# Score-bank ninth job, earlier layer-norm roots and a GpSimd add of squared query halves in a one-core transformer kernel

## The chip, the cores and the metric

The kernel runs on one core of a Trainium2 chip. The metric is the device time of one execution in microseconds (us); lower is better. A core has five engines that run their own instruction streams side by side and wait for each other by semaphores: TensorE (PE: matmuls, and the weight loads that feed them, PEld), VectorE (DVE), ScalarE (ACT), GpSimd (POOL) and SyncE (SP, which here only issues DMAs).

## The reference

The program computes two blocks on x (8 batches of 256 tokens, 256 features). Only the first attention is touched by the change:

```
x = x + tanh(g_xattn[0]) * L0_xattn(layernorm(x), ctx, ...)   # 16 heads of 128, 4 KV heads, rotary, RMS norm of q and k
x = x + tanh(g_ffn[0])   * L0_ffn(layernorm(x), ...)
x = x + tanh(g_xattn[1]) * L1_xattn(layernorm(x), ctx, ...)
x = x + tanh(g_ffn[1])   * L1_ffn(layernorm(x), ...)
```

In L0_xattn each query head is divided by the root of the mean of its squares over 128 features (RMS norm, `rms_norm` in the reference) and keys likewise; a query sees 64 context keys and the causal part of 256 own keys, so scores are 256 rows by 320 keys for each head.

## The kernel before

Layer 0's attention is written as a software pipeline over 64 pairs of heads (8 batches of 8 pairs). A Python loop over `slot` (from -6 to 67) is repeated in the block of every engine, and what an engine does in a slot is written out by hand; that is the order in which it works. In slot n the stages stand at different pairs:

- PE: `attend(n-3)` (13 matmuls, L1652, into bank bV), `project(n+6)` (12 matmuls, queries into bank bQ), `scores(n+1)` (16 matmuls, into pS for an even pair and pP for an odd one), the first job of the slot, `sums(n+6)` (L1636), `mix_heads(n-4)` (12 matmuls into bM), then the slot's other jobs. Slots below -5 or above the last pair leave out what doesn't exist.
- ACT: `exps(n)` (L451), `out_hi` (L461), `square(n+6)` (L435: bQ squared into sq), `query_hi(n+5)` (L441), `probs_hi(n)` (L469), and the high half of each job.
- DVE: the low half of each job, `out_lo` (L839), `rope(n+6)` (L801, L802), `inverse(n)` (L809, L810), `max_bias(n+1)` (L819, L822), `query_sums(n+6)` (L784: reads the sums out of PSUM), `probs_lo(n)` (L831).
- POOL: it first waits for the slot's turn (`p_lo`), then `query_lo(n+5)` (L1494), `query_sum(n+6)` (L1498, the rotary add), and the Newton steps of the inverse roots (`newton`, twelve small instructions, L1460 to L1463) and the additions and scalings of keys (L1470, L1478, L1483) in certain slots.

Values are kept as sums of two f16 halves ("hi" and "lo"), so each product is three matmuls (L255 to L257).

"Jobs" prepare the keys, values and transposed tokens of the next batch, one or two in a slot (`jobs`). Nearly all go through one PSUM bank, bR: PE fills it, ACT reads the high half out (`job_hi`), DVE the low half (`job_lo`) and counts `job_free`, and only then may PE fill it again. In this text a slot's position is n mod 8. Position 6 has two jobs: `key_turns(b,1)` and, in six of the eight batches, a further one, called the ninth here (`ctx_keys` in batches 1, 3 and 5 of the numbering b, `ctx_turns` in 2, 4 and 6; b is the batch that is prepared). PE comes to the ninth after `mix_heads`.

The sums of squares of a query head are a matmul on PE: for each of two tiles of 128 tokens, two halves of 64 features (`ab`) of sq are loaded as f32 weights and multiplied by the 128x2 selector hsel, the second accumulated on the first (4 matmuls in the code, two passes each in the trace, hence x8). PE's next `project` waits until DVE has read them (`ssq_read`).

Layer-norm statistics of the next batch's tokens are taken by DVE at position 4 (L769 to L779), their inverse roots by POOL at position 5, and applied by DVE at position 6 (`norm_tokens`, L872).

Of the kernel before, what the change touches and what calls it, by code (L numbers as in the profile page):

```python
# [18 lines left out]
P = 128  # L19
# [37 lines left out]
def flamingo_layers(nc, x_in, ctxT_in, gates_in, consts, w0, out):  # L57

    ctx = ExitStack()
    with ctx:  # L60
# [53 lines left out]
        def w1(name, k):  # L114
# [131 lines left out]
            wk_in wv_in rope_ready ln_guess wu_hi wu_lo wd_hi wd_lo ident_in rope_in wq_hi wq_lo wkv_hi wkv_lo  # L246
            wo_hi wo_lo wg_hi wg_lo ln_ready job_mm job_hi job_free k_sum k_guess k_scaled kc_scaled q_add
            q_guess rq_ready p_hi p_lo pt_even pt_odd q_even q_odd va_even va_odd""".split()
        s = {n: sem(n) for n in names}
# [26 lines left out]
        def jobs(slot):  # L276
# [9 lines left out]
            if b >= B:  # L286
# [5 lines left out]
                    [("tokens", b + 1)] if b + 1 < B else []][i]  # L292

        def job_bank(job):

            early = job in (("ctx_keys", 0), ("values", (0, 1)), ("key_turns", (0, 0)))
            return bV if early else bR

        JOB = {job: n for n, job in enumerate(j for slot in range(FIRST, LAST) for j in jobs(slot))}

        def q_bank(m):
# [3 lines left out]
        def freed_before(job):  # L305

            return max((k + 1 for other, k in JOB.items() if k < JOB[job] and job_bank(other) is job_bank(job)), default=0)
        KEY_JOBS = [job for job in JOB if job[0] in ("keys", "ctx_keys")]

# [95 lines left out]
        def _(act):  # L405
# [106 lines left out]
            for slot in range(FIRST, LAST):  # L512
                n, m = slot, slot + LAG
                now, before = jobs(slot), jobs(slot - 1)[1:]
                if 0 <= n < PAIRS:
                    exps(n, (0, 1))
                if 0 <= n - 3 < PAIRS:
                    out_hi(n - 3)
                for job in before:
                    job_hi(job)  # L520
                if 0 <= n < PAIRS:
# [160 lines left out]
        def _(dve):  # L682
# [250 lines left out]
            for slot in range(FIRST, LAST):  # L933
# [29 lines left out]
                if 1 <= b < B - 1:  # L963
                    if i == 4:
                        at = (b + 1) * NT
                        if b == 1:
                            dve.wait_ge(s["x_rest_in"], 16)
                        layer_stats(at, at + NT)
                        layer_values(at, at + NT)
                        guess(lnr[:, at:at + NT], lnv[:, at:at + NT]).then_inc(s["ln_guess"], 1)  # L970
# [477 lines left out]
        def _(pool):  # L1448
# [43 lines left out]
            def query_lo(m):  # L1492
                pool.wait_ge(s["q_hi"], m + 1)
                pool.tensor_tensor(qh[:, m % 2, 1], qa[:, m % 2], qh[:, m % 2, 0], ALU.subtract).then_inc(s["q_lo"], 1)  # L1494

            def query_sum(m):
                pool.wait_ge(s["q_rope"], m + 1)
# [10 lines left out]
            for slot in range(FIRST, LAST):  # L1508
# [22 lines left out]
                if 1 <= b < B and i == 4:  # L1531
                    scale_keys(b, 1)
                if m < PAIRS:
                    query_sum(m)
                if m % 4 == 3 and LAG <= m < PAIRS:
                    query_scales(m // 4)
                if 1 <= b < B:
                    if i == 3:
                        key_scales(b)
                    if i == 5 and b + 1 < B:  # L1540
                        at = (b + 1) * NT
# [34 lines left out]
        def _(pe):  # L1576
# [38 lines left out]
            def scores(n):  # L1615
# [4 lines left out]
                if n >= 2:  # L1620
                    pe.wait_ge(s["exp_done"], n - 1)
                g = (n % HP) // 2
                for t in range(NT):
# [8 lines left out]
            def sums(m):  # L1632
                pe.wait_ge(s["q_rope"], m + 1)
                for t in range(NT):
                    for ab in range(2):
                        last = pe.matmul(q_bank(m)[:, 2 * t:2 * t + 2], sq[:, ab * L + t * P:ab * L + (t + 1) * P], hsel[:, :],  # L1636
                                         start=(ab == 0), stop=(ab == 1), skip_group_check=True)
                last.then_inc(s["ssq_mm"], 1)
# [35 lines left out]
            def job_mm(job):  # L1674
                kind, of = job
                bank = job_bank(job)
                if freed_before(job):
                    pe.wait_ge(s["job_free"], freed_before(job))
# [410 lines left out]
```

## Time and profile before

| | before |
|---|---|
| median of 3 runs | 1358.98 us (1357.36 to 1359.84) |
| the profiled execution | 1356.0 us, of it a span of 1354.2 us from the first to the last instruction |
| PE, PEld busy | 1073.0 us, 745.8 us |
| DVE, ACT, POOL busy | 977.5 us, 650.3 us, 361.2 us |
| mean granted TensorE clock | 0.881 |

The span is some 2 us shorter than its execution. The attention of layer 0 takes the span's first 635 us or so; nothing of the change lies behind it. Busy times are sums over the whole program, whose stages have different limits, so the prediction reads single slots. A row of the timeline gives start and duration; "idle before" in square brackets is how long that engine waited, and for whom.

### The profile page before, as it was taken

How to read it: one execution, taken by the hardware profiler on the slowest of the kernel's cores; microseconds unless marked ns; L12 is line 12 of the kernel's file. 1: busy time of each engine (PE TensorE's matmuls, PEld its weight loads, DVE VectorE, ACT ScalarE, POOL GpSimd, SP SyncE). 2: the span in 40 equal slices, each digit the busy share in tenths (PEclk: the TensorE clock that was granted, in tenths of full speed). 3: DMA queues.
4: the chain of work that ended last, by engine and by line, in shares of the span. 5: the costliest groups of instructions: out<-in, count | busy, mean ns of one | idle time of the engine just before them, and what ended most of it. 6: DMA issues, size and time to landing. Idle time of an engine off the chain costs nothing.

```text
span 1354.2 us, 22047 instructions
## 1 busy us (share of the span) xinstructions
PE 1073.0 (79%) x7596; PEld 745.8 (55%) x7596; DVE 977.5 (72%) x2431; ACT 650.3 (48%) x1840; POOL 361.2 (27%) x631
## 2 busy tenths in 40 slices
PE   3788989898989999865999999974554554787876
PEld 2456868777777777753556565642323332444443
DVE  4678888878787888774445445457888888677775
ACT  3366777777676767772232322225345443131231
POOL 2635464546454645300000000013223342000000
PEclk9778999999999999987999999986666666798898
DMA  6346756655565565763200000000000000000000
GB/s 238 97 89 120 157 112 110 113 103 110 109 113 104 110 109 104 183 91 113 94 1 1 1 1 1 0 1 1 1 1 1 1 0 1 0 1 16 16 17 16
DMA packets 181055, 83.18 MB, mean 61 GB/s; under 512 B 140240, under 2 KB 174160, under 8 KB 180176
## 3 DMA queue, kind: packets, MB, share of 16 engines
q1 hardware_dynamic: 178496, 74.43, 26.3%
q10 hardware_dynamic: 2448, 7.35, 1.9%
q8 instruction: 60, 0.98, 0.3%
q14 instruction: 51, 0.42, 0.1%
HBM read 20.93 MB, written 2.10 MB: 17 GB/s over the span
## 4 chain that ended last, share of the span: by engine, by line
PE 51%; DVE 30%; issue 6%; ACT 5%; POOL 3%; DMA 3%; ACTq 1%; DVEq 0%; POOLq 0%
PE bV L1652 5%; PE pS L255 4%; PE pS L256 4%; PE pS L257 4%; PE pP L255 3%; PE pP L256 3%; PE pP L257 3%; DVE pk L831 2%; PE bR L255 2%; PE bR L257 2%; PE bR L256 2%; PE bQ L1636 2%; DMA raw<-pk 2%; DVE mx L1218 1%; PE bM L255 1%
## 5 line engine op out<-in xcount | busy, mean ns | idle before, releaser
L469 ACT ACTIVATE pk<-p,einvp 128x192 f16<-128x192 f32 (+1 forms) x256 | 109.1, 496 | 57.9 <-DVE einvp L810 57.9
L1100 DVE SCALAR_TENSOR_TENSOR hh<-pP,sg 128x512 f32<-128x512 f32 x64 | 44.1, 691 | 122.6 <-PE pP L257 112.3
L1652 PE MATMUL bV<-raw,va 128*128 128x256 f16 x832 | 113.0, 292 | 17.0 <-DMA raw<-pk 10.5
L1494 POOL TENSOR_TENSOR qh<-qa,qh 128x512 f16<-128x512 f32 x64 | 74.0, 1156 | 174.7 <-ACT qh L441 174.6
L583 ACT ACTIVATE sg<-pS 128x512 f32<-128x512 f32 x64 | 38.0, 596 | 161.8 <-PE pS L257 161.8
L831 DVE SCALAR_TENSOR_TENSOR pk<-p,einvp,pk 128x192 f16<-128x192 f32 (+1 forms) x256 | 106.8, 478 | 11.7 <-ACT pk L469 10.3
L1652 PEld LDWEIGHTS bV<-raw,va 128*128 128x128 f16 x832 | 86.4, 105 | 34.8 <-DMA raw<-pk 10.8
L1555 POOL COPY ctxd<-ctxT 128x128 f16<-128x128 f16 x32 | 8.0, 292 | 338.4 <-DVE k1p L1160 338.4
L255 PE MATMUL bQ<-xT,parts 128*128 128x256 f16 x244 | 69.5, 285 | 18.7 <-DVE rv L784 11.8
L461 ACT ACTIVATE oT<-bV 128x512 f16<-128x512 f32 x64 | 38.0, 594 | 95.3 <-PE bV L1652 95.1
L1498 POOL TENSOR_TENSOR qa<-qa,qs 128x512 f32<-128x512 f32 x64 | 81.3, 1270 | 0.2
L839 DVE SCALAR_TENSOR_TENSOR oT<-bV,oT 128x512 f16<-128x512 f32 x64 | 43.8, 684 | 49.6 <-ACT oT L461 49.5
L1566 POOL TENSOR_TENSOR e<-e,ei 128x512 f32<-128x512 f32 x32 | 38.2, 1193 | 154.6 <-DVE ei L1209 154.4
L1636 PEld LDWEIGHTS bQ<-hsel,sq 128*128 128x128 f32 x488 | 62.8, 194 | 21.3 <-DVE qs L802 16.9
L255 PE MATMUL bM<-parts,oT 128*128 128x256 f16 x256 | 71.3, 278 | 3.8 <-DVE x L844 3.8
L648 ACT ACTIVATE sg<-pS 128x512 f32<-128x512 f32 x40 | 23.7, 593 | 104.1 <-PE pS L257 104.1
L256 PE MATMUL bM<-parts,oT 128*128 128x256 f16 x256 | 71.4, 279 | 0.0
L257 PE MATMUL bM<-parts,oT 128*128 128x256 f16 x256 | 71.4, 279 | 0.0
L451 ACT ACTIVATE p<-pP,ebias,rq 128x320 f32<-128x320 f32 (+1 forms) x128 | 70.9, 556 | 0.8 <-DVE ebias L822 0.7
L451 ACT ACTIVATE p<-pS,ebias,rq 128x320 f32<-128x320 f32 (+1 forms) x128 | 70.9, 556 | 0.1
L1636 PE MATMUL bQ<-hsel,sq 128*128 128x2 f32 x488 | 61.9, 249 | 10.4 <-DVE qs L802 10.0
L256 PE MATMUL bQ<-xT,parts 128*128 128x256 f16 x244 | 69.3, 284 | 0.0
(411 smaller groups left out, 3595.6 us busy)
## 6 DMA issues: line engine op xcount, KB each, us to landing
raw<-qh SPq DMA_DIRECT2D x256, 64.0 KB, 2.1
va<-va SPq DMA_DIRECT2D x40, 128.0 KB, 2.9
raw<-in_w_l SPq DMA_DIRECT2D x1, 4096.0 KB, 13.9
va<-vC SPq DMA_DIRECT2D x24, 128.0 KB, 2.9
raw<-in_w_q SPq DMA_DIRECT2D x2, 1024.0 KB, 13.5
raw<-in_w_kv SPq DMA_DIRECT2D x2, 1024.0 KB, 13.6
raw<-in_w_o SPq DMA_DIRECT2D x1, 2048.0 KB, 8.3
raw<-in_w_g ACTq DMA_DIRECT2D x1, 2048.0 KB, 9.5
```

The lines of the kernel that those rows point to most:

```text
L255: pe.matmul(out_ap, lhsT[0], rhs[0], start=first, stop=False, skip_group_check=True)
L256: pe.matmul(out_ap, lhsT[0], rhs[1], start=False, stop=False, skip_group_check=True)
L257: return pe.matmul(out_ap, lhsT[1], rhs[0], start=False, stop=last, skip_group_check=True)
L451: last = act.activation(p[:, n % 2, hh, cols], PAIR_BANKS[n % 2][:, hh, cols], ACT.Exp, bias=ebias[:, n % 2, j:j + 1], scale=rq[:, (n // H ...
L469: last = act.activation(pk[:, n % 2, hh, HI_AT[t]:HI_AT[t] + SPAN[t]], p[:, n % 2, hh, AT[t]:AT[t] + SPAN[t]], ACT.Copy, scale=einvp[:, n ...
L831: last = dve.scalar_tensor_tensor(out=pk[:, n % 2, hh, lo:lo + SPAN[t]], in0=p[:, n % 2, hh, AT[t]:AT[t] + SPAN[t]], scalar=einvp[:, n % 2 ...
L839: dve.scalar_tensor_tensor(out=oT[:, 1, n % O_RING, :], in0=bV[:, :], scalar=1.0 / PS, in1=oT[:, 0, n % O_RING, :], op0=ALU.mult, op1=ALU. ...
L1100: dve.scalar_tensor_tensor(out=hh32[:, u % 2, :], in0=[bPa, bPb][u % 2][:, :], scalar=HS / WS, in1=sg[:, u % 2, :], op0=ALU.mult, op1=ALU. ...
L1494: pool.tensor_tensor(qh[:, m % 2, 1], qa[:, m % 2], qh[:, m % 2, 0], ALU.subtract).then_inc(s["q_lo"], 1)
L1498: pool.tensor_tensor(qa[:, m % 2], qa[:, m % 2], qs[:, :, :], ALU.add).then_inc(s["q_add"], 1)
L1636: last = pe.matmul(q_bank(m)[:, 2 * t:2 * t + 2], sq[:, ab * L + t * P:ab * L + (t + 1) * P], hsel[:, :], start=(ab == 0), stop=(ab == 1), ...
L1652: last = pe.matmul(bV[:, t * 2 * P:(t + 1) * 2 * P], va[:, b % 2, of, cols], pT[:, r, :, turned, :], start=(k == 0), stop=(k == len(terms) ...
```

## The change

There are four edits.

1. The ninth job gets another bank: bS0, the first half of the score banks pS, instead of bR. PE no longer waits for the first job's `job_free` there but for the end of the slot's exponentials (`exp_done`), and the first score matmuls of the next batch wait for the ninth's `job_free`.
2. ACT's `job_hi` of the extra jobs of the slot before comes ahead of `out_hi`.
3. Layer-norm statistics move from position 4 to position 0 on DVE, the roots from position 5 to position 2 on POOL. `norm_tokens` stays at position 6.
4. POOL adds the two halves of sq in place (`square_sum`, new), between `query_lo` and `query_sum`. PE's `sums` then has one matmul for each token tile instead of two, and waits for POOL.

```diff
--- before.py
+++ after.py
...
@@ -291,12 +291,21 @@
                     [("key_turns", (b, 0))], [("key_turns", (b, 1))] + other,
                     [("tokens", b + 1)] if b + 1 < B else []][i]
 
+        NINTH = [job for slot in range(HP - 2, PAIRS, HP) for job in jobs(slot)[1:]]
+
+        JOB_BANKS = {"r": bR, "v": bV, "s": bS0}
+
+        def bank_name(job):
+
+            early = job in (("ctx_keys", 0), ("values", (0, 1)), ("key_turns", (0, 0)))
+            return "v" if early else "s" if job in NINTH else "r"
+
         def job_bank(job):
 
-            early = job in (("ctx_keys", 0), ("values", (0, 1)), ("key_turns", (0, 0)))
-            return bV if early else bR
+            return JOB_BANKS[bank_name(job)]
 
         JOB = {job: n for n, job in enumerate(j for slot in range(FIRST, LAST) for j in jobs(slot))}
+        JOB_SLOT = {job: slot for slot in range(FIRST, LAST) for job in jobs(slot)}
 
         def q_bank(m):
 
@@ -304,7 +313,8 @@
 
         def freed_before(job):
 
-            return max((k + 1 for other, k in JOB.items() if k < JOB[job] and job_bank(other) is job_bank(job)), default=0)
+            return max((k + 1 for other, k in JOB.items() if k < JOB[job] and bank_name(other) == bank_name(job)),
+                       default=0)
         KEY_JOBS = [job for job in JOB if job[0] in ("keys", "ctx_keys")]
 
 
@@ -514,10 +524,10 @@
                 now, before = jobs(slot), jobs(slot - 1)[1:]
                 if 0 <= n < PAIRS:
                     exps(n, (0, 1))
+                for job in before:
+                    job_hi(job)
                 if 0 <= n - 3 < PAIRS:
                     out_hi(n - 3)
-                for job in before:
-                    job_hi(job)
                 if 0 <= n < PAIRS:
                     exps(n, (2,))
                 if slot == FIRST:
@@ -961,7 +971,7 @@
                 if slot == -2:
                     norm_tokens(1)
                 if 1 <= b < B - 1:
-                    if i == 4:
+                    if i == 0:
                         at = (b + 1) * NT
                         if b == 1:
                             dve.wait_ge(s["x_rest_in"], 16)
@@ -1493,6 +1503,10 @@
                 pool.wait_ge(s["q_hi"], m + 1)
                 pool.tensor_tensor(qh[:, m % 2, 1], qa[:, m % 2], qh[:, m % 2, 0], ALU.subtract).then_inc(s["q_lo"], 1)
 
+            def square_sum(m):
+                pool.wait_ge(s["q_sq"], m + 1)
+                pool.tensor_tensor(sq[:, 0:L], sq[:, 0:L], sq[:, L:2 * L], ALU.add).then_inc(s["q_sq_sum"], 1)
+
             def query_sum(m):
                 pool.wait_ge(s["q_rope"], m + 1)
                 pool.tensor_tensor(qa[:, m % 2], qa[:, m % 2], qs[:, :, :], ALU.add).then_inc(s["q_add"], 1)
@@ -1531,13 +1545,14 @@
                 if 1 <= b < B and i == 4:
                     scale_keys(b, 1)
                 if m < PAIRS:
+                    square_sum(m)
                     query_sum(m)
                 if m % 4 == 3 and LAG <= m < PAIRS:
                     query_scales(m // 4)
                 if 1 <= b < B:
                     if i == 3:
                         key_scales(b)
-                    if i == 5 and b + 1 < B:
+                    if i == 2 and b + 1 < B:
                         at = (b + 1) * NT
                         pool.wait_ge(s["ln_guess"], b)
                         newton(lnr[:, at:at + NT], lnv[:, at:at + NT], ra[:, 28:28 + NT]).then_inc(s["ln_ready"], 1)
@@ -1619,6 +1634,8 @@
                     pe.wait_ge(s["job_free"], max(JOB["key_turns", (b, 1)], JOB["ctx_turns", b]) + 1)
                 if n >= 2:
                     pe.wait_ge(s["exp_done"], n - 1)
+                if n % HP == 0 and n and len(jobs(n - 2)) > 1:
+                    pe.wait_ge(s["job_free"], JOB[jobs(n - 2)[1]] + 1)
                 g = (n % HP) // 2
                 for t in range(NT):
                     for hh in range(2):
@@ -1631,10 +1648,10 @@
 
             def sums(m):
                 pe.wait_ge(s["q_rope"], m + 1)
+                pe.wait_ge(s["q_sq_sum"], m + 1)
                 for t in range(NT):
-                    for ab in range(2):
-                        last = pe.matmul(q_bank(m)[:, 2 * t:2 * t + 2], sq[:, ab * L + t * P:ab * L + (t + 1) * P], hsel[:, :],
-                                         start=(ab == 0), stop=(ab == 1), skip_group_check=True)
+                    last = pe.matmul(q_bank(m)[:, 2 * t:2 * t + 2], sq[:, t * P:(t + 1) * P], hsel[:, :],
+                                     start=True, stop=True, skip_group_check=True)
                 last.then_inc(s["ssq_mm"], 1)
 
             def attend(n):
@@ -1674,6 +1691,8 @@
             def job_mm(job):
                 kind, of = job
                 bank = job_bank(job)
+                if job in NINTH:
+                    pe.wait_ge(s["exp_done"], JOB_SLOT[job] + 1)
                 if freed_before(job):
                     pe.wait_ge(s["job_free"], freed_before(job))
                 if kind == "tokens":
```

Where a row stands on an engine, before and after. First POOL, from the last Newton step of the key roots (ra and rk, end of position 3) through positions 4 and 5 of an even batch. Before:

```order
L1463 TENSOR_TENSOR rk<-rk,ra 128x12
L1478 TENSOR_TENSOR kr<-kr,rk 128x512
L1494 TENSOR_TENSOR qh<-qa,qh 128x512
L1478 TENSOR_TENSOR kr<-kr,rk 128x512
L1498 TENSOR_TENSOR qa<-qa,qs 128x512
L1483 TENSOR_TENSOR krC<-krC,rk 128x512
L1494 TENSOR_TENSOR qh<-qa,qh 128x512
L1498 TENSOR_TENSOR qa<-qa,qs 128x512
```

After; sq holds the squares:

```order
L1473 TENSOR_TENSOR rk<-rk,ra 128x12
L1488 TENSOR_TENSOR kr<-kr,rk 128x512
L1504 TENSOR_TENSOR qh<-qa,qh 128x512
L1488 TENSOR_TENSOR kr<-kr,rk 128x512
L1508 TENSOR_TENSOR sq<-sq 128x256
L1512 TENSOR_TENSOR qa<-qa,qs 128x512
L1493 TENSOR_TENSOR krC<-krC,rk 128x512
L1504 TENSOR_TENSOR qh<-qa,qh 128x512
L1508 TENSOR_TENSOR sq<-sq 128x256
L1512 TENSOR_TENSOR qa<-qa,qs 128x512
```

The new row (L1508, the add of two 128x256 halves) stands behind `query_lo` and, at position 4, also behind the second of the two key scalings. Every slot with a query pair has one such row.

Then DVE, from the rotary products to the low half of the probabilities at position 4 of the first batch. Before:

```order
L801 TENSOR_TENSOR qa<-bQ,cosAB 128x512
L802 TENSOR_TENSOR qs<-bQ,sinAB 128x512
L809 RECIPROCAL einv<-esum 128x4
L810 TENSOR_SCALAR einvp<-einv 128x4
L819 TENSOR_REDUCE negmax<-pP 128x2 x2
L822 TENSOR_TENSOR ebias<-negmax,rq 128x4
L769 BN_STATS stats<-x 128x6 x2
L772 BN_AGGR mv<-stats 128x2 x2
L776 TENSOR_SCALAR lnv<-mv 128x2
L779 TENSOR_SCALAR lnr<-lnv 128x2
```

And after, the same stretch at position 0 of the second batch:

```order
L819 RECIPROCAL einv<-esum 128x4
L820 TENSOR_SCALAR einvp<-einv 128x4
L829 TENSOR_REDUCE negmax<-pP 128x2 x2
L832 TENSOR_TENSOR ebias<-negmax,rq 128x4
L779 BN_STATS stats<-x 128x6 x2
L782 BN_AGGR mv<-stats 128x2 x2
L786 TENSOR_SCALAR lnv<-mv 128x2
L789 TENSOR_SCALAR lnr<-lnv 128x2
L794 TENSOR_SCALAR rv<-bQ 128x4
L841 SCALAR_TENSOR_TENSOR pk<-p,einvp,pk 128x192 x2
```

The four kinds of statistics rows (BN_STATS to the guess of lnr) now come between `max_bias` and the reading of the query sums (rv) at position 0.

Last PE, the end of position 6 and the start of position 7 in an even batch (krC holds context keys, bM the output sums). Before:

```order
L256 MATMUL bM<-parts,oT 128x256
L257 MATMUL bM<-parts,oT 128x256
L1712 MATMUL bR<-ident,krC 128x64 x4
L1652 MATMUL bV<-raw,va 128x256 x13
L255 MATMUL bQ<-xT,parts 128x256
```

After:

```order
L256 MATMUL bM<-parts,oT 128x256
L257 MATMUL bM<-parts,oT 128x256
L1731 MATMUL pS<-ident,krC 128x64 x4
L1669 MATMUL bV<-raw,va 128x256 x13
L255 MATMUL bQ<-xT,parts 128x256
```

The place of the ninth job is the same; its bank is pS instead of bR.

## Rows read from the trace of the kernel before

**Rows 1.** The page: PE busy (share of the span), instructions.

```profile
PE 1073.0 (79%) x7596; PEld 745.8 (55%) x7596; DVE 977.5 (72%) x2431; ACT 650.3 (48%) x1840; POOL 361.2 (27%) x631
```

**Rows 2.** Timeline, position 3: start us, us, engine, line, out<-in, xcount, [idle before <-releaser].

```profile
302.85 0.18 PEld L255 LDWEIGHTS bM<-parts,oT 128*128 128x128 f16 x1
...
304.16 1.41 PEld L1652 LDWEIGHTS bV<-raw,va 128*128 128x128 f16 x13
...
307.19 0.60 ACT L435 ACTIVATE sq<-bQ 128x512 f32<-128x512 f32 x1
...
307.69 0.62 ACT L441 ACTIVATE qh<-qa 128x512 f16<-128x512 f32 x1
...
308.45 1.16 POOL L1494 TENSOR_TENSOR qh<-qa,qh 128x512 f16<-128x512 f32 x1 [5.04 <-ACT qh L441]
...
309.56 1.27 POOL L1498 TENSOR_TENSOR qa<-qa,qs 128x512 f32<-128x512 f32 x1
...
309.61 1.08 PEld L1636 LDWEIGHTS bQ<-hsel,sq 128*128 128x128 f32 x8
...
310.52 0.18 PEld L255 LDWEIGHTS bM<-parts,oT 128*128 128x128 f16 x1
...
310.86 0.16 DVE L822 TENSOR_TENSOR ebias<-negmax,rq 128x4 f32<-128x4 f32 x1
```

**Rows 3.** Groups of POOL: the one f32 add-sized operation on 128x256.

```profile
L1506 POOL TENSOR_TENSOR cosR<-cosR,kw 128x256 f32<-128x256 f32 x1 | 0.7, 724 | 6.5 <-DMA gates<-in_gates 6.5
```

**Rows 4.** Timeline, positions 1, 2, 4: key work of POOL, statistics of DVE.

```profile
291.47 1.27 POOL L1470 TENSOR_TENSOR kr<-kr,ks 128x512 f32<-128x512 f32 x1 [3.66 <-DVE ks L892]
...
299.78 1.29 POOL L1470 TENSOR_TENSOR kr<-kr,ks 128x512 f32<-128x512 f32 x1
...
317.18 1.04 POOL L1478 TENSOR_TENSOR kr<-kr,rk 128x512 f32<-128x512 f32 x1
...
319.38 0.74 DVE L769 BATCH_NORM_STATS2 stats<-x 128x6 f32<-128x256 f32 x2
...
320.64 0.17 DVE L779 TENSOR_SCALAR lnr<-lnv 128x2 int32<-128x2 int32 x1
```

**Rows 5.** Timeline, positions 6 and 7 with ninth job; first row from slot -2.

```profile
55.59 0.73 DVE L872 TENSOR_SCALAR ks<-x,mv,lnr 128x256 f32<-128x256 f32 x2
...
264.93 2.49 DVE L872 TENSOR_SCALAR ks<-x,mv,lnr 128x256 f32<-128x256 f32 x2 [0.38 <-POOL lnr L1463]
...
269.72 0.10 PEld L255 LDWEIGHTS bR<-parts,ctxT 128*128 128x128 f16 x1 [4.69 <-DVE kT L915]
...
272.26 2.50 PEld L1652 LDWEIGHTS bV<-raw,va 128*128 128x128 f16 x12 [0.28 <-issue]
...
279.02 0.97 PEld L1636 LDWEIGHTS bQ<-hsel,sq 128*128 128x128 f32 x8 [0.74 <-DVE qs L802]
...
279.83 0.18 PEld L255 LDWEIGHTS bM<-parts,oT 128*128 128x128 f16 x1
```

**Rows 6.** Timeline: the bias at position 7, first and last of six.

```profile
143.65 0.16 DVE L822 TENSOR_TENSOR ebias<-negmax,rq 128x4 f32<-128x4 f32 x1
...
485.12 0.17 DVE L822 TENSOR_TENSOR ebias<-negmax,rq 128x4 f32<-128x4 f32 x1
```

**Rows 7.** Timeline, the slots before the first pair.

```profile
22.64 1.78 PEld L1636 LDWEIGHTS bQ<-hsel,sq 128*128 128x128 f32 x8 [2.56 <-DVE qs L802]
...
27.80 1.26 POOL L1498 TENSOR_TENSOR qa<-qa,qs 128x512 f32<-128x512 f32 x1
...
56.08 1.31 PEld L1636 LDWEIGHTS bQ<-hsel,sq 128*128 128x128 f32 x8
...
59.02 1.15 POOL L1494 TENSOR_TENSOR qh<-qa,qh 128x512 f16<-128x512 f32 x1
```

**Rows 8.** Windows: busy us (xcount) of PE, PEld, DVE, ACT, POOL; PEclk; DMA; GB/s.

```profile
80.00:90.00 10.00, 7.82 (x43) 5.53 (x42) 7.89 (x19) 6.55 (x16) 4.94 (x7) 0.67 0.62 132
...
520.00:550.00 30.00, 24.31 (x217) 20.12 (x216) 25.13 (x51) 21.81 (x55) 14.00 (x22) 1.00 0.56 112
```

More of the change, by code:

```diff
@@ L246, in flamingo_layers @@
             wk_in wv_in rope_ready ln_guess wu_hi wu_lo wd_hi wd_lo ident_in rope_in wq_hi wq_lo wkv_hi wkv_lo
-            wo_hi wo_lo wg_hi wg_lo ln_ready job_mm job_hi job_free k_sum k_guess k_scaled kc_scaled q_add
-            q_guess rq_ready p_hi p_lo pt_even pt_odd q_even q_odd va_even va_odd""".split()
+            wo_hi wo_lo wg_hi wg_lo ln_ready q_sq_sum job_mm job_hi job_free k_sum k_guess k_scaled kc_scaled
+            q_add q_guess rq_ready p_hi p_lo pt_even pt_odd q_even q_odd va_even va_odd""".split()
         s = {n: sem(n) for n in names}
```

## The prediction

> **What bounds the kernel now.** I read the page first, then the timeline of one ordinary slot, then the list of waits, which led to position 6 and its ninth job. The page says only that PE is the busiest engine, at 79% [rows 1]. The ordinary slot says more. At position 3 one `mix_heads` begins at 302.85 and the next at 310.52: the slot is 7.67 us long, and PE's weight loads follow one another through all of it [rows 2]. PE is the bound there, and any time by which `sums` starts later is added to the slot. Beside it runs a second chain, with little slack. `attend` starts at 304.16, so ACT squares at 307.19 (after `project`), makes the high half at 307.69 to 308.31, POOL makes the low half at 308.45 and is free for the next instruction at 309.56; PE starts `sums` at 309.61 [rows 2]. Before the change nothing of this ties `sums` to POOL.
>
> The exception is position 6 with a ninth job. PE has 4.69 us without a weight load before it, waiting for DVE's kT [rows 5]: DVE is held up in `norm_tokens`, whose two instructions take 2.49 us. The job and the `attend` behind it then run at half clock: 12 weight loads of `attend` take 2.50 us where 13 take 1.41 in rows 2 [rows 2, 5]. From the end of `mix_heads` (269.72 - 4.69 = 265.03) to the end of the next one (279.83 + 1.31, the length of 302.85 to 304.16 in rows 2, = 281.14) this costs 16.1 us [rows 2, 5], against 7.67 for a slot.
>
> **The change part by part, against the profiled execution of 1356.0 us.**
>
> *Ninth job in the score bank.* Its wait is for the slot's last exponentials, which follow the square by about a microsecond and are long over when PE gets there. PE goes straight from `mix_heads` to the job. What is late next: `scores` of the next batch waits for the ninth's low half on DVE, behind kT and `out_lo`; I put that some 3.5 us after `attend` starts, where `project` ends 2.7 us after it, a gap of 0.7 that the slot's later wait (below) hides. Cover gone, it would cost that 0.7. The 16.1 us become 1.1 (six matmuls at full clock, half of the 2.1 they take from 269.72 to 271.83) plus one slot of 7.9: 7.1 us saved. With the short transposes of even batches I take 6.2. The order of ACT's two instructions is a condition of this and costs nothing by itself: it stands in the slot's gap before `out_hi`.
>
> *Layer-norm roots.* POOL's newton leaves position 5, so `norm_tokens` no longer waits. It meets no busy POOL either, and should take about 0.73 us as in slot -2 rather than 2.49 [rows 5]. This lies off the path once the ninth doesn't wait for DVE. The statistics take 1.43 us of DVE (319.38 to 320.81) [rows 4] and at position 0 stand ahead of `probs_lo` and then of the keys' rotary products, for which POOL's key addition at position 1 waits (291.47) [rows 4]. That addition stands ahead of `query_lo` and the new add.
>
> *The add on POOL.* One 128x256 operation with two inputs took 0.724 us [rows 3]. Bounds from elsewhere: half of 1.27 (0.63) and the whole of a 128x512 add (1.27) [rows 2]; I take the same-sized row, 0.72. It starts where `query_sum` does now, 309.56, ends 310.28, and about 0.1 us passes before PE starts `sums` (as between 308.31 and 308.45 from ACT to POOL): 310.4 instead of 309.6 [rows 2]. `sums` itself is half as long: 8 loads took 0.81 us after an idle PE (279.02 to 279.83) [rows 5], so 0.40. `mix_heads` starts at 310.8 instead of 310.52, and the slot is 7.94 us long: +0.27. PE does less and waits for more. The loop closes, since the next square waits for the next `project`.
>
> Now the positions, each from its own order on POOL:
> - 0, 3, 5, 6: 7.94 each. (5 and 6 have short jobs and are a little shorter than 7.67 now; a short job no longer helps.)
> - 1: statistics push POOL's key addition about 1.5 us, to 3.9 us into the slot; with its 1.27, then `query_lo` 1.15 and the add: 8.75.
> - 2: the Newton steps begun at position 1 (now ending at 299.78) end later, then 1.29 of keys [rows 4], then the same: 8.5.
> - 4: two key scalings of 1.04 us [rows 4] stand ahead of the add, the second one between `query_lo` and it: 9.06.
> - 7: 7.94, plus the ninth 0.5 (even) or 1.1 (odd).
>
> A batch comes to 66.5 us (even) or 67.1 (odd). Today five batches take 485.12 - 143.65 = 341.5 us [rows 6]; 3 x 66.5 + 2 x 67.1 = 333.7. Term: -7.8.
>
> *First batch.* Slots 0 to 2 are paced by weight conversions on ACT and DVE (no change); 3 to 6 lose 3.7 (0.3, 2.1 at position 4, which starts from a shorter slot there, 0.9, 0.4), the ninth saves 7.1: -3.4. *Batch of slots 48 to 55*: no ninth job, 0.3 + 0.3 + 0.9 + 0.3 for its first four slots, and weight pieces pace the rest: +2.0. *Slots 56 and 57*, the last with queries: 0.5 each, +1.0.
>
> *Start-up.* Here the chain is bare. `sums` of pair 0 starts at 22.64, but POOL reaches its first query only at 27.80, after it has waited for the tables [rows 7]: the first `sums` moves to 28.6, and all of PE's stream behind it by 6. One microsecond of this is slack; the rotary products, keys and weight halves follow 5.0 later. The second tie comes at slot -2: `sums` at 56.08 needs nothing of POOL, and will stand behind Newton steps, `query_lo` (59.02 to 60.17) and two adds, so at 61.6 [rows 7], 5.5 later on top. Slack I find for 0.7. Term: +9.8 (5.0 if the second tie is absorbed by waits for keys, 11 at most).
>
> *The clock.* At position 4 of an odd batch (short job) PE will be idle some 2.6 us ahead of `sums`. In 80 to 90 us, with PE idle 2.3 us ahead of 88.14, the granted clock was 0.67; in 520 to 550, with gaps of up to 2.2 us, it was 1.00 [rows 8]. I expect the lower level of 1.2 GHz for a few microseconds behind the gap, at a price between 1.2 and 2.4 us (12 loads of `attend` at half clock alone lose 1.1) [rows 2, 5], 1.7 taken, three times: +5.1.
>
> Sum: 9.8 - 3.4 - 7.8 + 2.0 + 1.0 + 5.1 = +6.7 us, so 1362.7 for the profiled execution. The median of the runs, 1358.98, is 3 us above that execution's time; 1358.98 + 6.7 = 1365.7.
>
> **A rule weighed.** Two small DVE instructions stretch when POOL works: `norm_tokens` takes 2.49 us against 0.73 [rows 5]. The Trainium skill (SBUF — State Buffer, section "Who interferes with whom") says why: DVE's second port pair is shared with GpSimd as an exclusive lock, and a DVE instruction with two SBUF inputs, or tensor_scalar in its two-port mode, waits for GpSimd's whole instruction. By that rule the trace agrees with the first, and there is a consequence against this change: the bias row has two SBUF inputs.
>
> **Rivals.**
> 1. *The clock holds* (22%). As above without its term: +1.6, 1360.6. For: 520 to 550 held 1.00 through 2.2 us [rows 8]. Against: 88.14, with little more.
> 2. *The add is hidden, the gaps are won* (12%). Place: ordinary slots. If POOL's add ends before PE gets to `sums` (309.61), slots stay at 7.67 and the ninth saves 3 x 7.1 + 3 x 6.2 = 39.9 us; with start-up +9.8, -30: 1329. It decides at one point: `query_lo` must end by 308.8 in the slot of rows 2. Against: it starts at 308.45 and takes 1.16 [rows 2].
> 3. *DVE becomes the bound* (9%). `query_sum` would end 0.7 later than now (311.5 instead of 310.83), and the bias, ready at 310.86 [rows 2], would wait for it: +0.5 us of DVE in each slot, with the statistics in a slot that is full. DVE now has 1.2 us of gaps in such a slot, so I expect these to absorb it; if they don't, slots come to 8.2: 56 x 0.25 = 14 more, 1380.
> 4. *The ninth doesn't let go* (7%). If `scores` waits for DVE as long as the job did, about 3 us a batch come back: +18, 1384. Against: kT is no longer behind 2.49 us of `norm_tokens`.
>
> **How the numbers follow.** The forecast, 1365.7 us, has 50%, with 4 us of error in its terms to either side (start-up 5 to 11, a slot's add 0.63 to 1.27, which at the upper end would be +0.5 in some 56 slots and so +25, unlikely with a same-sized row at hand). What this kernel's measurement can tell from no change is 0.2%, 2.7 us: 1356.3 to 1361.7. Faster: all of rival 2, 0.04 of rival 1, 0.02 of the forecast: 0.18. Within: 0.14 of rival 1 and 0.06 of the forecast: 0.20. Slower: 0.62. Range 1353 to 1379, which leaves out rivals 2 and 4 and part of 3.
>
> **What would show it.** In the profile of the changed kernel: `sums` in ordinary slots with an idle PE of 0.7 to 2.6 us ahead, released by POOL's sq, `query_lo` and the add back to back; a slot of 7.9 instead of 7.67; no gap ahead of the ninth job; `norm_tokens` at 0.7 us; the bias of pair 0 at about 74 us; PEclk below 1 behind position 4 of odd batches. Wrong if `sums` is released by DVE, if position 1, 2 or 4 stays under 8 us, or if the bias of pair 0 comes before 70 us.

## The result

The changed kernel takes 1369.62 us (median of 5 runs, 1367.27 to 1372.94) against 1358.98 us before: 1.0089 times the time, interval 1.0063 to 1.0115. It is slower, by 10.6 us. The forecast was 1365.7 us with a range of 1353 to 1379.

| | before | after |
|---|---|---|
| median | 1358.98 us | 1369.62 us |
| the profiled execution, and its span | 1356.0, 1354.2 us | 1372.84, 1371.0 us |
| mean granted TensorE clock | 0.881 | 0.881 |

The profiled executions lie 16.8 us apart, 6 more than the medians; where those 6 come from is told below.

### The profile page after: what moved, and what is told of

It is laid out like the page before. It is cut to its first block, busy times and chain, and to the rows that moved or that the text cites. A ratio compares the mean times of both kernels' runs of the same rounds, so it can differ in the third digit from the quotient of the medians.

```text
span 1371.0 us, 21671 instructions
## 1 busy us (share of the span) xinstructions
PE 1048.0 (76%) x7340; PEld 715.7 (52%) x7340; DVE 991.3 (72%) x2431; ACT 653.0 (48%) x1840; POOL 409.3 (30%) x695
## 4 chain that ended last, share of the span: by engine, by line
PE 45%; DVE 26%; POOL 13%; issue 7%; ACT 5%; DMA 3%; ACTq 1%; SPq 0%; DVEq 0%; POOLq 0%
PE bV L1669 5%; POOL qh L1504 4%; PE pS L255 3%; PE pS L256 3%; PE pS L257 3%; PE pP L255 3%; PE pP L256 3%; PE pP L257 3%; POOL sq L1508 2%; PE bM L255 2%; PE bQ L1653 2%; PE bM L257 2%; PE bM L256 2%; DMA raw<-pk 2%; ACT qh L451 1%
## 5 line engine op out<-in xcount | busy, mean ns | idle before, releaser
L1669 PE MATMUL bV<-raw,va 128*128 128x256 f16 x832 | 111.8, 290 | 20.8 <-DMA raw<-pk 15.4
L1653 PE MATMUL bQ<-hsel,sq 128*128 128x2 f32 x244 | 36.4, 254 | 78.6 <-POOL sq L1508 78.6
L1653 PEld LDWEIGHTS bQ<-hsel,sq 128*128 128x128 f32 x244 | 33.1, 196 | 98.9 <-issue 89.9
L255 PE MATMUL bM<-parts,oT 128*128 128x256 f16 x256 | 73.0, 285 | 3.9 <-DVE x L854 3.9
L257 PE MATMUL bM<-parts,oT 128*128 128x256 f16 x256 | 73.8, 288 | 0.0
L256 PE MATMUL bM<-parts,oT 128*128 128x256 f16 x256 | 73.4, 287 | 0.0
```

What stands on the lines that cost most here:

```text
L255: pe.matmul(out_ap, lhsT[0], rhs[0], start=first, stop=False, skip_group_check=True)
L256: pe.matmul(out_ap, lhsT[0], rhs[1], start=False, stop=False, skip_group_check=True)
L257: return pe.matmul(out_ap, lhsT[1], rhs[0], start=False, stop=last, skip_group_check=True)
L1653: last = pe.matmul(q_bank(m)[:, 2 * t:2 * t + 2], sq[:, t * P:(t + 1) * P], hsel[:, :], start=True, stop=True, skip_group_check=True)
L1669: last = pe.matmul(bV[:, t * 2 * P:(t + 1) * 2 * P], va[:, b % 2, of, cols], pT[:, r, :, turned, :], start=(k == 0), stop=(k == len(terms) ...
```

## The profile after

The page and the list of PE's waits between 60 and 640 us (engine, line, what it waited for: us in total, times, longest). The first row answers to [rows 1]; the second gives each engine's share of the chain of work that ended last.

```profile
PE 1048.0 (76%) x7340; PEld 715.7 (52%) x7340; DVE 991.3 (72%) x2431; ACT 653.0 (48%) x1840; POOL 409.3 (30%) x695
...
PE 45%; DVE 26%; POOL 13%; issue 7%; ACT 5%; DMA 3%; ACTq 1%; SPq 0%; DVEq 0%; POOLq 0%
...
PE bQ L1653 <- POOL sq L1508: 68.9, 58, 3.7
PE bV L1669 <- DMA raw<-pk: 15.4, 1, 15.4
```

PE does 256 matmuls less and is busy 25 us less, and still the kernel is longer. The row to read is the third: 58 times `sums` waits for POOL's add, 68.9 us in all. In the kernel before the same list has no row that names POOL; its largest are kT at position 6:

```profile
PE bR L1712 <- DVE kT L915: 15.2, 3, 5.1
PE bR L255 <- DVE kT L915: 13.4, 3, 4.6
```

Those 28.6 us are gone after the change; in their place the first scores of the next batch wait 4.0 us in six waits. So one wait was exchanged for another that comes in every slot.

The timeline of after, first the ordinary slot (position 3, as [rows 2]), then position 4 of the same kernel with 2.46 us of idle PE, twice, and the end of position 6, where the ninth job used to wait [rows 5]:

```profile
309.50 0.18 PEld L255 LDWEIGHTS bM<-parts,oT 128*128 128x128 f16 x1
...
313.85 0.60 ACT L445 ACTIVATE sq<-bQ 128x512 f32<-128x512 f32 x1
...
315.11 1.16 POOL L1504 TENSOR_TENSOR qh<-qa,qh 128x512 f16<-128x512 f32 x1 [1.18 <-ACT qh L451]
316.23 0.72 POOL L1508 TENSOR_TENSOR sq<-sq 128x256 f32<-128x256 f32 x1
316.91 1.27 POOL L1512 TENSOR_TENSOR qa<-qa,qs 128x512 f32<-128x512 f32 x1
317.06 0.52 PEld L1653 LDWEIGHTS bQ<-hsel,sq 128*128 128x128 f32 x4 [0.92 <-issue]
...
317.42 0.18 PEld L255 LDWEIGHTS bM<-parts,oT 128*128 128x128 f16 x1
317.52 0.68 DVE L832 TENSOR_TENSOR ebias<-negmax,rq 128x4 f32<-128x4 f32 x1
...
258.78 0.52 PEld L1653 LDWEIGHTS bQ<-hsel,sq 128*128 128x128 f32 x4 [2.46 <-issue]
260.45 1.41 PEld L1669 LDWEIGHTS bV<-raw,va 128*128 128x128 f16 x13
...
392.30 0.52 PEld L1653 LDWEIGHTS bQ<-hsel,sq 128*128 128x128 f32 x4 [2.46 <-issue]
393.97 2.67 PEld L1669 LDWEIGHTS bV<-raw,va 128*128 128x128 f16 x13
...
275.67 0.72 DVE L882 TENSOR_SCALAR ks<-x,mv,lnr 128x256 f32<-128x256 f32 x2
...
276.28 0.10 PEld L255 LDWEIGHTS pS<-parts,ctxT 128*128 128x128 f16 x1
...
277.47 1.51 PEld L1669 LDWEIGHTS bV<-raw,va 128*128 128x128 f16 x13
```

In the ordinary slot the square is ready at 314.45, but `query_lo` stands ahead of the add on POOL, and itself waits for ACT. The add ends 2.5 us after the square, PE has been idle 0.92 us, and from one `mix_heads` to the next (309.50 to 317.42) the slot takes 7.92 us where it took 7.67. At position 4 the same wait is 2.46 us. At position 6 the ninth job follows `mix_heads` at once, in the score bank, and `norm_tokens` takes 0.72 us instead of 2.49.

The bias of a pair is a good milestone, since it is made once in each slot. Its starts, and the differences by stage, in us (profiled executions):

| stretch, bias to bias | before | after | change |
|---|---|---|---|
| start to pair 0 | 64.21 | 73.85 | +9.64 |
| pair 0 to 8 | 79.44 | 77.59 | -1.85 |
| pair 8 to 48 (five batches) | 341.47 | 334.68 | -6.79 |
| pair 48 to 56 | 66.07 | 70.28 | +4.21 |
| pair 56 to 63 | 46.61 | 51.82 | +5.21 |
| pair 63 to the end of the span | 756.40 | 762.78 | +6.38 |

The last row holds the 6 us by which the profiled executions differ more than the medians: 4.9 us of it is one wait of `attend` for the transposed probabilities (the row raw<-pk above: 15.4 us against 10.5 before). Their last transposes go out at 612.55 us, and a weight load of 2 MB at 613.46. The same wait was 8.7, 10.4, 11.4 and 17.5 us in the profiled executions of four of the kernels below, whose code is the same there. It differs between executions, so I don't count it to the change. Nor does it go with the add: in runs 2 and 7, which have the add in the same place, the stretch behind pair 63 took 758.6 and 755.2 us.

The first row of the table isn't the same in every execution either. The kernel before and the kernels of runs 1, 3 and 4 have the same start-up code, and their bias of pair 0 comes at 64.21, 68.30, 67.43 and 65.12 us; the changed kernel and those of runs 2 and 7 share theirs too, with 73.85, 78.39 and 78.39. So the add does make the start-up longer, but +9.64 is one of the differences between these two groups, which go from 5.6 to 14.2 us.

## Experiments

Kernels that change one edit at a time come first, then ones that move the add, then one that bounds it. Each is timed against the kernel before on the same chip (whose median was 1357.6 to 1358.3 us there).

**1. All but the add** (edit 4 undone).

```diff
-                    square_sum(m)
                     query_sum(m)
...
-                pe.wait_ge(s["q_sq_sum"], m + 1)
                 for t in range(NT):
+                    for ab in range(2):
```

> The changed kernel with the fourth edit undone: four matmuls of sums again, no add on POOL, the ninth job in the score bank and the early layer-norm roots kept. Theory A (the wait of sums for POOL costs what was won): ordinary slots fall back to 7.67 us, the pair-0 bias comes at 64 us again, and the six gaps at position 6 stay away: 1359 - 39.9 + some 3 for what DVE then limits, so about 1322 us. Theory B (the ninth job in the score bank is what costs, because scores wait for it, and the add is cheap): 1359 or above. Theory C (most of the slowdown is the lower clock behind new idle time): the same order as A, about 1325, since the idle time goes too; C is told from A by the slots' lengths at full clock.

Measured: 1320.53 us (1318.63 to 1324.32), ratio 0.9729 [0.9692, 0.9766]. The other three edits bring 37 us, and the add costs 49 on top of them. That splits by bias into 5.6 us at the start, 6.0 in the first batch, 23.0 in the five batches, 9.3 in pairs 48 to 63, and 4.7 behind them, of which 4.0 is the wait for raw<-pk. (The 5.6 starts from run 1's late start-up, 68.30.)

**2. The add alone** (before with edit 4).

```diff
+                    square_sum(m)
                     query_sum(m)
```

> The kernel before with the fourth edit alone. Theory A: start-up +9.8 us, each of seven batches +4 us (0.27 in a full slot, some 0.8 at position 2, 1.4 at position 4, 0.5 at 5 and 6), +5 in the last slots: about 1359 + 43 = 1402 us. Theory B: within 5 us of 1359. Theory D (the pool add also takes the port from DVE and so makes the gap at position 6 longer): over 1410.

Measured: 1404.22 us (1396.1 to 1407.48), ratio 1.0359 [1.0317, 1.04]. The add costs 46 us here, so its whole price hardly depends on the other edits. Its parts do: by bias 14.2 us fall at the start and 15.6 in the five batches, where run 1 gave 5.6 and 23.0, and PE's waits for kT at position 6, 28.6 us before, are down to 2.0. With the ninth job in its old bank, the wait for POOL takes the place of much of that wait.

**3. The ninth job alone** (edits 1 and 2).

```diff
-            return bV if early else bR
+            return JOB_BANKS[bank_name(job)]
```

> The kernel before with the ninth job's bank and ACT's order changed, and nothing else. Theory A: PE goes straight to the job, but DVE is still held up some 2.5 us in norm_tokens, so the first scores of the next batch wait some 3 us instead of 0.7: 39.9 - 6 x 2.4 = 26 us saved, about 1333 us. If norm_tokens didn't matter to it, the same as with the early roots, about 1322. Theory B: 1359 or above.

Measured: 1324.78 us (1324.08 to 1325.57), ratio 0.9763 [0.9727, 0.9799]: 33 us, 8 more than I expected. Position 7, with the wait before it, takes 10.7 to 11.1 us where it took 14.6 to 16.3: about 4.6 us saved in each of the six batches with a ninth job, 27 of the 33. Of DVE's lateness less comes back at the next batch's `scores` than I had allowed, 10.5 us in six waits where the job waited 28.6:

```profile
PE pS L255 <- DVE krC L911: 5.3, 3, 1.9
PE pS L255 <- DVE kT L929: 5.2, 3, 1.7
```


**4. The layer-norm roots alone** (edit 3).

```diff
-                    if i == 4:
+                    if i == 0:
...
-                    if i == 5 and b + 1 < B:
+                    if i == 2 and b + 1 < B:
```

> The kernel before with the layer-norm statistics at position 0 and the roots at position 2, and nothing else. Theory A: norm_tokens no longer meets a busy POOL (2.49 us to 0.7) and no longer waits (0.4 to 1.0), so PE's gap before the ninth job falls from 4.7 or 5.4 us to about 2.4: 6 x 2.4 = 14 us saved, 1345 us; up to 10 more where the clock then holds. If moving the statistics costs as much at position 1 as it gives at position 6: 1359.

Measured: 1342.42 us (1340.56 to 1344.22), ratio 0.9899 [0.9863, 0.9936]: 15 us. Alone, edits 1 and 2 bring 33 and edit 3 brings 15, together 37 (run 1) and not 48: both work on the same wait at position 6, kT behind `norm_tokens`, and what one has taken the other can't.

**5. The old sums for the first six pairs.** In the start-up POOL reaches its first query late, so pairs 0 to 5 get the old eight matmuls without POOL.

```diff
-                    square_sum(m)
+                    if m >= LAG:
+                        square_sum(m)
```

> The changed kernel, but the six query pairs before slot 0 keep the four matmuls of sums and don't wait for POOL. Theory A: the start-up term goes, 8 to 10 us, and nothing else changes: about 1360 us, with the pair-0 bias at 64 to 68 us instead of 73.85. Rival: the late bias is the weights' DMAs landing later in some executions; then 1368 to 1370.

Measured: 1361.24 us (10 runs, 1355.09 to 1366.17), ratio 1.0021 [1.0, 1.0042], which is 8.4 us below the changed kernel. The bias of pair 0 comes at 66.94 instead of 73.85. The start-up term is real: 8.4 us, as much as four fifths of the net 10.6. The rival is not quite empty, since the bias of pair 0 also moves by some 4 us between executions of the same start-up code (above), but the medians speak for the term.

**6. The same add, ahead of `query_lo`.** One line moves; the work is the same on every engine.

```diff
+                if m < PAIRS:
+                    square_sum(m)
                 if 1 <= m <= PAIRS:
                     query_lo(m - 1)
...
-                    square_sum(m)
                     query_sum(m)
```

> The changed kernel with one thing moved: POOL's add of squares stands ahead of query_lo instead of behind it. Theory A: in a full slot the halves are then added before PE comes to sums, and the slot is no longer set by POOL; it is 7.2 to 7.7 us instead of 7.9, while query_lo ends 0.7 us later and DVE's inverse waits for it by that much. At positions 1 and 2 the key addition and the Newton steps still stand ahead. About 1330 us. Rival (POOL's total work or the shared port sets the slots, wherever the add stands): 1365 to 1370.

Measured: 1321.23 us (1318.5 to 1329.6), ratio 0.9756 [0.9704, 0.9809]: 48.4 us below the changed kernel, more than expected. Its timeline at position 3, and the row of POOL's add among PE's waits:

```profile
296.09 0.60 ACT L445 ACTIVATE sq<-bQ 128x512 f32<-128x512 f32 x1
...
296.83 0.73 POOL L1508 TENSOR_TENSOR sq<-sq 128x256 f32<-128x256 f32 x1
...
297.33 0.68 DVE L812 TENSOR_TENSOR qs<-bQ,sinAB 128x512 f32<-128x512 f32 x1
297.52 1.15 POOL L1504 TENSOR_TENSOR qh<-qa,qh 128x512 f16<-128x512 f32 x1
...
298.06 0.57 PEld L1654 LDWEIGHTS bQ<-hsel,sq 128*128 128x128 f32 x4 [0.17 <-DVE qs L812]
...
298.64 1.27 POOL L1512 TENSOR_TENSOR qa<-qa,qs 128x512 f32<-128x512 f32 x1
...
299.92 0.16 DVE L832 TENSOR_TENSOR ebias<-negmax,rq 128x4 f32<-128x4 f32 x1
...
PE bQ L1654 <- POOL sq L1508: 18.8, 19, 3.4
```

The add now starts 0.14 us after the square (296.69) and is over at 297.56, before DVE's sine product is (298.01), which `sums` needs anyway: the add is hidden. PE's wait for it falls from 68.9 to 18.8 us, by 50.1, and the time by 48.4. In such a slot the add's 0.72 us are not the cost; the cost was the instruction that stood ahead of it, and what that one waited for.

**7. The changed kernel with the roots back in their old place** (edit 3 undone).

```diff
-                    if i == 0:
+                    if i == 4:
...
-                    if i == 2 and b + 1 < B:
+                    if i == 5 and b + 1 < B:
```

> The changed kernel with the third edit undone: statistics at position 4, roots at position 5. Theory A: position 1 falls from 8.7 to 7.9 us in five batches (-4), but POOL's Newton steps at position 5 now also hold up the add at position 6 by some 3 us, and norm_tokens takes 2.5 us again and delays the scores of the next batch by 1 to 2 us: 6 x 4 = +24, so about 1390 us. Rival (the roots' place is neutral, as it nearly was without the add): 1366 to 1370.

Measured: 1392.15 us (1386.3 to 1402.33), ratio 1.0269 [1.0203, 1.0335]. Undoing edit 3 costs 22.5 us with the add, 4 without it (run 3 against run 1).

**8. Half the sums and no add**, a bound: run 1 with one matmul for each token tile in `sums` instead of two. It leaves out the squares of the second half of each head's features.

```diff
                 for t in range(NT):
-                    for ab in range(2):
-                        last = pe.matmul(q_bank(m)[:, 2 * t:2 * t + 2], sq[:, ab * L + t * P:ab * L + (t + 1) * P], hsel[:, :],
-                                         start=(ab == 0), stop=(ab == 1), skip_group_check=True)
+                    last = pe.matmul(q_bank(m)[:, 2 * t:2 * t + 2], sq[:, t * P:(t + 1) * P], hsel[:, :],
+                                     start=True, stop=True, skip_group_check=True)
```

> The kernel without the add (edits one to three), with only two matmuls of sums: the squares of the second half of a head's features are left out of the sum. It prices what edit four gives PE when nothing waits for POOL. Theory A: 0.45 us in the slots that PE bounds (positions 0, 3 and some others), nothing in those that DVE bounds: 5 batches x 4 x 0.45 = 9 us below 1320.5, about 1311. If DVE bounds nearly all of them: 1318 to 1321.

Measured: 1305.66 us (1304.37 to 1307.25), ratio 0.9619 [0.9581, 0.9656]. Halving `sums` is worth 14.9 us if the halves came added for nothing. In this order of work edit 4 can bring no more than that.

**9. The add ahead of `query_lo`, and the old sums for the first six pairs** (runs 5 and 6 together).

```diff
+                if LAG <= m < PAIRS:
+                    square_sum(m)
                 if 1 <= m <= PAIRS:
                     query_lo(m - 1)
```

> The changed kernel with both repairs: POOL adds the squares ahead of query_lo instead of behind it (as in e6, 1321 us), and the first six pairs, which are squared in the start-up, have their sums made by the eight old matmuls without a wait for POOL (as in e5, which brought 8.4 us). Theory A (start-up and ordinary slots are separate terms that add up): the bias of pair 0 back at 64 to 68 us, against 76.27 in e6; batches of 60.8 us as in e6; 1321 - 9 = 1312 us, range 1308 to 1317. Rival (the start-up's loss is taken up behind it, by weight pieces that pace slots 0 to 8): the bias of pair 0 is early but that of pair 8 stands at 146 as in e6, and the time stays within 1318 to 1324.

Measured: 1310.02 us (1309.0 to 1315.48), ratio 0.9662 [0.963, 0.9694]. The bias of pair 0 is back at 67.58 and the batches are those of run 6, so the two terms add up, as expected. This version beats the kernel before by 48 us and the changed one by 60, and it is 10.5 us below run 1: with the add in the right place edit 4 is a gain, and its ratio stands close to that of the bound in run 8 (0.9619).

**10. The add ahead of `query_lo`, the roots in their old place.**

```diff
-                    if i == 2 and b + 1 < B:
+                    if i == 5 and b + 1 < B:
```

> The changed kernel with the add ahead of query_lo (as in e6, 1321 us) and the layer-norm roots and statistics back in their old places (slots 5 and 4 of a batch). With the add behind query_lo that return cost 22 us (e7 against the changed kernel), and without any add 4 us (e3 against e1). Theory A (late roots hurt because norm_tokens and kT are late for the next batch's scores, whatever happens in an ordinary slot, and the ordinary slots' slack decides how much): 4 to 8 us more than e6, 1327, range 1322 to 1333, with position 7 of a batch near 10 to 11 us and other positions as in e6. Rival (the 22 us belong to Newton steps that delay POOL's add at positions 5 and 6, wherever the add stands): 1335 to 1345, with positions 5 and 6 longer by 1 us or more.

Measured: 1347.47 us (6 runs, 1343.43 to 1352.02), ratio 0.9927 [0.9904, 0.9951]: 26 us above run 6, far from the 4 to 8 that I expected and just above the rival's range. Position 6 shows why (timeline, and one row of PE's waits):

```profile
265.58 0.19 POOL L1470 TENSOR_TENSOR ra<-lnr 128x2 f32<-128x2 f32 x1
...
268.62 0.19 POOL L1473 TENSOR_TENSOR lnr<-lnr,ra 128x2 f32<-128x2 f32 x1
268.76 0.72 POOL L1508 TENSOR_TENSOR sq<-sq 128x256 f32<-128x256 f32 x1
268.85 1.95 DVE L882 TENSOR_SCALAR ks<-x,mv,lnr 128x256 f32<-128x256 f32 x2 [0.95 <-POOL lnr L1473]
269.44 1.20 POOL L1504 TENSOR_TENSOR qh<-qa,qh 128x512 f16<-128x512 f32 x1
269.60 0.52 PEld L1654 LDWEIGHTS bQ<-hsel,sq 128*128 128x128 f32 x4 [3.60 <-issue]
...
272.61 0.15 PEld L255 LDWEIGHTS pS<-parts,ctxT 128*128 128x128 f16 x1 [0.28 <-issue]
...
PE bQ L1654 <- POOL sq L1508: 35.8, 19, 3.5
```

Twelve Newton steps of the layer-norm roots (265.58 to 268.81) stand ahead of the add of position 6, and `sums` waits 3.60 us for it; `norm_tokens` then waits for the roots as well and is stretched to 1.95 us, and the ninth job behind the idle PE runs with gaps of 0.28 us between its weight loads. From one `sums` to the next this position takes 10.1 us where run 6 takes 6.9, and position 5 only 7.6 for 7.1; position 7, where my theory looked for the whole loss, adds 0.8 to 1.7. So the rival's mechanism was right, at one position and not at two: once `sums` waits for POOL, any work on POOL ahead of the add is on PE's path. My theory had blamed only DVE. It also says what edit 3 is for in this kernel: 4 us without the add, over 20 with it.

What the add's use of the SBUF costs DVE when nothing waits for the add was not tried.

## Why the prediction was right, point by point

It came out right in sign, and 4 us from the median, with its mechanism (`sums` waits for POOL's add behind `query_lo`) as the runs showed it and most of its terms near their size. That the total is so near is in part luck, as the sum below shows. By its steps:

- *Start-up, +9.8.* Measured +9.6 in this pair of executions. The first `sums` starts at 28.24 (28.6 predicted), the bias of pair 0 at 73.85 ("about 74"). The second tie comes one slot earlier than predicted: at slot -3 `sums` stands at 56.65 where it stood at 47.07, +9.6 already, behind the Newton steps of the key roots and `query_lo`, and at slot -2, where the prediction put it, at 66.16 for 56.08, +10.1. In after, then the row of slot -3 in before:

```profile
27.40 0.72 POOL L1508 TENSOR_TENSOR sq<-sq 128x256 f32<-128x256 f32 x1
...
28.24 0.93 PEld L1653 LDWEIGHTS bQ<-hsel,sq 128*128 128x128 f32 x4 [8.01 <-issue]
...
54.41 0.21 POOL L1473 TENSOR_TENSOR rk<-rk,ra 128x12 f32<-128x12 f32 x1
54.70 1.15 POOL L1504 TENSOR_TENSOR qh<-qa,qh 128x512 f16<-128x512 f32 x1
55.81 0.72 POOL L1508 TENSOR_TENSOR sq<-sq 128x256 f32<-128x256 f32 x1
...
56.65 0.93 PEld L1653 LDWEIGHTS bM<-hsel,sq 128*128 128x128 f32 x4 [8.47 <-issue]
```

```profile
47.07 1.78 PEld L1636 LDWEIGHTS bM<-hsel,sq 128*128 128x128 f32 x8 [2.50 <-DVE qs L802]
```

  Run 5 took the waits away and got 8.4 us back, and run 9 got 11.2 against run 6. The size is right; the match to 0.2 us is luck, since start-ups of the same code lie some 4 us apart.
- *Slots.* From one `sums` to the next, the changed kernel takes 8.71 us at position 1 (8.75 predicted), 8.67 at 2 (8.5), 7.93 at 3 (7.94), 8.91 at 4 (9.06), 7.92 and 7.91 at 5 and 6 (7.94), for batch 3 from 224.56 on. The chain square, `query_lo`, add, `sums` is thus the slot, as the prediction built it.
- *Five batches, -7.8, without the clock.* Measured -6.8 with one drop of the clock in them (1.7), so -8.5 without.
- *First batch, -3.4.* Measured -1.85. The missing 1.6 us lie mostly in slot 3, whose predicted +0.3 became +1.7 from one `sums` to the next (8.98 us for 7.32): PE had been idle for 3.30 us ahead of `sums` of slot 2, and the clock fell behind it (granted clock 0.50 between 108 and 110 us; in before it was 0.98 from 96 to 112). The prediction had no clock term here.

```profile
105.69 0.52 PEld L1653 LDWEIGHTS bQ<-hsel,sq 128*128 128x128 f32 x4 [3.30 <-issue]
...
106.83 2.11 PEld L1669 LDWEIGHTS bV<-raw,va 128*128 128x128 f16 x13 [0.62 <-issue]
```

- *Slots 48 to 55, +2.0.* Measured +4.2, of which 1.7 is the clock behind 526.89: +2.5. A second fall, behind 2.90 us of idle PE at 546.36, stands in a slot that took 9.6 us where it took 9.8.
- *Slots 56 and 57, +1.0.* This is the term that was mis-sized: +5.2 between the biases of pairs 56 and 63. In slots without a job PE has less to do while POOL's chain is as long as ever, so PE idles 1.97 us ahead of `sums`, and behind two such gaps the clock fell (below). From the bias of pair 57 to that of 59 the two slots took 9.57 and 8.88 us where they took 7.12 and 6.74, +2.45 and +2.14 instead of 0.5 each. The slot before, with the same gap and no fall, took 8.04, so in the first of the two the fall is 1.5 us and the chain 0.9. The windows of after and then of before show it, PEclk behind the five busy times:

```profile
556.00:610.00 54.00, 45.10 (x360) 36.34 (x360) 38.80 (x86) 40.05 (x106) 11.41 (x20) 0.87 0.66 139
```

```profile
551.00:600.00 49.00, 39.47 (x353) 32.89 (x350) 37.85 (x86) 39.73 (x106) 8.82 (x17) 0.97 0.65 146
```

- *Clock, +5.1.* Idle PE of 2.46 us ahead of `sums` at position 4 of odd batches (2.6 predicted), three times. Behind two of them (392.30 and 526.89) the slot took 10.6 us instead of 8.9, behind the one at 258.78 it didn't: +3.4. The price of one, 1.7 us, is right. The count was one too high at this position, and the term didn't foresee at least four falls elsewhere, where `attend` took 1.41 us before: at 106.83 in the first batch, and at 548.42, 566.57 and 575.52 from slot 54 on. What they cost is counted in the terms of those slots.
- *The tail, nothing.* +6.4 in the profiled executions, 4.9 of it the wait for raw<-pk.

The measured terms add up to 9.6 - 1.85 - 8.5 + 2.5 + 5.2 + 3.4 + 6.4 = 16.8 us. Without the 4.9 of the wait for raw<-pk it is 11.9, beside 10.6 between the medians and 6.7 predicted. The forecast also took the median to lie as far above the profiled execution as before (3 us above); here it lies 3.2 us below it. So in the profiled executions the sum was 10 us short, and only the medians bring it to 4.

The rivals: the clock didn't hold (1). The add was not hidden and the gaps not won in ordinary slots (2), for the reason given against it; run 6 is that rival made true, by one moved line, and gave 1321 where 1329 was worked out. The ninth job did let go (4): `scores` of the next batch has a gap of 1.04 us (0.7 predicted):

```profile
281.34 0.10 PEld L255 LDWEIGHTS pS<-kT,raw 128*128 128x128 f16 x1 [1.04 <-issue]
```

Rival 3 deserves a closer look, since its mechanism is there and its price is not. The bias takes a median 162 ns before and 678 ns after; 317.52 + 0.68 is 318.20, just when POOL's `query_sum` ends (316.91 + 1.27). In the stretch of the middle batches the 39 biases come to 10.48 us before (second fence) and 21.72 after (first fence):

```profile
152.00:486.00 334.00, 21.72 (x39) 0.99 0.58 117
```

```profile
145.00:485.00 340.00, 10.48 (x39) 0.96 0.60 115
```

DVE's gaps absorbed it: it waits in the same slots for PE, and slots are 7.92 and not 8.2. By the rule of the Trainium skill (SBUF — State Buffer, section "Who interferes with whom") a DVE instruction with two SBUF inputs contends with a GpSimd instruction that reads SBUF, over a port pair that is an exclusive lock. The trace agrees, with 0.68 us where 0.16 is the undisturbed time; and in run 6, where `query_sum` is over at 299.91, the bias of 299.92 takes 0.16.

## What to carry to other kernels

When work is moved to an idle engine, ask not how long it takes there but what stands ahead of it in that engine's order, and what that waits for: the same adds of 0.72 us cost 49 us in all behind `query_lo` and nothing that could be seen in an ordinary slot ahead of it. A new tie between two engines also puts everything else on the helper's path (start-up tables, Newton steps), so each stage needs its own look, and the first few iterations may need the old form. Measure parts alone before judging a bundle: three edits here were worth 37 us, hidden by the place of the fourth.

## What the runs showed of the hardware

- The granted clock doesn't follow the length of an idle stretch alone. In one execution 13 weight loads of `attend` took 1.41 us behind an idle PE of 2.46 us (258.78) and 2.67 us behind one of the same length in the same place of another batch (392.30). Idle stretches of 1.97 us were followed by 1.41 us once (555.95), and by more here:

```profile
563.98 0.52 PEld L1653 LDWEIGHTS bQ<-hsel,sq 128*128 128x128 f32 x4 [1.97 <-issue]
...
566.57 2.16 PEld L1669 LDWEIGHTS bV<-raw,va 128*128 128x128 f16 x13
...
573.56 0.52 PEld L1653 LDWEIGHTS bQ<-hsel,sq 128*128 128x128 f32 x4 [1.97 <-issue]
...
575.52 2.71 PEld L1669 LDWEIGHTS bV<-raw,va 128*128 128x128 f16 x13
```

  2.7 us is the lower of the two levels, 1.2 GHz, for all 13; 2.16 us is that level for part of them. What else decides was not found.
- DMA transposes issued at 612.55 us, with a weight load of 2 MB behind them at 613.46, took 20.3 us to land (median, the load 20.6), and PE's wait for them differed between 8.7 and 17.5 us from one profiled execution to the next. These 8.8 us are not far below the 10.6 of the whole change.
